# A gated cross-attention and expert layer on eight cores: transposed heads in a ring of three banks, rows of maxima in free columns of the score banks, projections by part, and batch 0's output after its last AV

### What does this kernel compute?

```python
# attention: 16 heads of 16, sequence 256, width 256, fp32
xq = layernorm(x) @ wq.T;  xk = ctx @ wk.T;  xv = ctx @ wv.T      # split into heads
scores = einsum('bhqd,bhkd->bhqk', xq, xk) / sqrt(16)
attn = softmax(where(causal, scores, -inf))
x = x + tanh(g_xattn) * (einsum('bhqk,bhkd->bhqd', attn, xv) merged @ wo.T)
# experts: 8, top 2 of softmax(gate), width 1024
h = layernorm(x);  gate_e = count_e * (sum of the top two scores)
inter_e = h @ wi.T + bi + (h @ A_e.T) @ B_e.T
out = sum_e gate_e * (relu(inter_e) @ w2.T + bo)
x = x + tanh(g_ffn) * out
```

### Which lines change?

- The maxima go into rows in another way. ScalarE spreads them into every second column of `max_cols`, whose other columns are zero (`spread_maxima`, between the two exponentials of a step), TensorE transposes them with two instructions (`transpose_maxima`), within the odd steps of sc from 3 on, into columns 384 to 511 of the banks of S, and VectorE adds them into q's rest from there (`take_rows`). Only the last group has a step R of its own. S has two pairs of banks, (0,1) and (2,3).
- The transposed heads have banks one by one: head j of pair k takes bank 4, 5 or 7 in turn (up to pair 8, then 4 and 5, or 0 and 1 for pairs 11, 13 and 15), and the exponential is one instruction for each head, 128x384.
- The second column set of wk_hi and wq_hi is copied by GpSimd (`second_columns`), the rests of both sets are made by VectorE (`doubled_rests`). The projections of k and q are steps for each part, and v of batch 0 comes after sc 0. WARM_UP is 20.
- The ten splits are steps of the list, spread until ahead of sc 13's exponential.
- `oT` of batch 0, both, follow sc 15 directly (the last AV of that batch stands ahead of it), in banks 7 and 6; `wo` of batch 0 comes after the first AV of batch 1.
- In the feed-forward part `down 0 1` comes ahead of x2T 1, `m1 1` comes after `base 1 0`, `base 1 1` ahead of up1, and the last up2 ahead of the first down of batch 1.

```diff
-WARM_UP = 24
+WARM_UP = 20
...
-    ("kh", 0), ("xT", 0), ("k", 0), ("q", 0), ("v", 0), ("kh", 1),
+    ("part", "k", 0, (0, 0)), ("xT", 0), ("part", "k", 0, (1, 0)), ("k", 0), ("part", "q", 0, (0, 0)), ("part", "q", 0, (1, 0)),
+    ("q", 0), ("part", "k", 1, (0, 0)), ("part", "k", 1, (1, 0)),
...
-    if kind in ("S", "ST"):
-        return ((0, 1), (2, 3), (4, 5))[fill[1] % 3 if kind == "S" or fill[1] < 12 else 1 + fill[1] % 2]
+    if kind == "S" or kind == "R":
+        return ((0, 1), (2, 3))[fill[1] % 2]
+    if kind == "ST":
+
+        k, j = fill[1:]
+        return (ST_RING[(2 * k + j) % 3] if k < 9 else j if k in (11, 13, 15) else 4 + j,)
...
-        return (((7, 7), (5, 6))[b][fill[2]],)
+        return (((7, 6), (5, 6))[b][fill[2]],)
...
+            def transpose_maxima(u, dst):
+                pe.wait_ge(max_cols_ready, u + 1)
+                for t in range(T):
+                    last = nc.tensor.transpose(dst[:, t, :], max_cols[:, u % 2, t, :], ident[:])
+                return last
...
-                elif kind == "R":
...
-                    for t in range(T):
-                        for j in range(4):
-                            last = mm(ps[HSLOT * j:HSLOT * (j + 1), t * P:(t + 1) * P], neg_max[:, quad, j, t:t + 1].to_broadcast([P, HSLOT]),
-                                      ident[:], start=(t == 0), stop=True, skip_group_check=True)
...
+                copy(max_cols[:, u % 2].rearrange("p t (j r c) -> p (t j) r c", j=4, c=2)[:, :, :, 1],
+                     neg_max[:, quad].rearrange("p t j -> p (t j)").unsqueeze(2).to_broadcast([P, T * 4, HD])).then_inc(max_cols_ready, 1)
...
-                        wait_full(act, ("ST", k))
-                        dst = probs[:, u % PSLOTS, j0 * 3 * P:(j0 + 2) * 3 * P].rearrange("p (j t) -> p j t", j=2)
-                        nc.scalar.activation(dst, pair_of(("ST", k)), ACT.Exp, scale=SCALE).then_inc(taken[nth(("ST", k))[0]], 1)
+                        for j in range(2):
+                            if j == 1:
+                                spread_maxima(s[1])
+                            fill = ("ST", k, j)
+                            wait_full(act, fill)
+                            nc.scalar.activation(probs[:, u % PSLOTS, (j0 + j) * 3 * P:(j0 + j + 1) * 3 * P], ps_of(fill)[:, 0:3 * P],
+                                                 ACT.Exp, scale=SCALE).then_inc(taken[nth(fill)[0]], 1)
...
+            def take_rows(u, fill):
+
+                quad, _ = heads_of(2 * u)
+                low = q2_lo[:, quad, :].rearrange("p (t c) -> p t c", t=T)
+                v.scalar_tensor_tensor(out=low, in0=low, scalar=parity[:, 0:1], in1=rows_place(fill), op0=ALU.mult,
+                                       op1=ALU.add).then_inc(taken[nth(fill)[0]], 1)
+
+            def doubled_rests(n):
+                _, dst, stage = weights[n]
+                dve.wait_ge(w_hi, n + 1)
+                v.tensor_tensor(into_half(dst[1], 0), as_staged(stage), into_half(dst[0], 0), ALU.subtract)
+                dve.wait_ge(second_hi, n + 1)
+                v.tensor_tensor(into_half(dst[1], 1), as_staged(stage), into_half(dst[0], 1), ALU.subtract).then_inc(doubled_lo, 1)
```

More of the change, by code:

```diff
@@ L126, in fills_of @@
     if kind == "sc":
-        return [(name, n) for name, n in (("S", step[1]), ("ST", step[2])) if n is not None]
-    if kind in ("kh", "k", "q"):
-        return [(kind[0], b, m) for m in range(2)]
+        return [("S", n) for n in step[1:2] if n is not None] + [("ST", k, j) for k in step[2:3] if k is not None for j in range(2)]
+    if kind == "part":
+        return [(step[1], step[2], m) for m in range(2)]
+    if kind in ("k", "q"):
+        return [(kind, b, m) for m in range(2)]
     if kind == "base":
@@ L142 @@
 DOWN_BANKS = ((4,), (6, 5))
-NO_FILL = ("out", "warm", "ln2", "first", "second", "bias")
+NO_FILL = ("out", "split", "X", "warm", "ln2", "first", "second", "bias")
 FILL_AT, _count, _last = {}, {}, {}
@@ L534, in step @@
                 kind, b = s[0], s[1]
-                if kind in ("ln2", "first", "second", "bias", "raw", "out"):
+                if kind in ("X", "split", "ln2", "first", "second", "bias", "raw", "out"):
                     return
@@ L678, in step @@
                     return
+                if kind == "split":
+                    split_weight(FFN_PIECES[s[1]])
+                    return
                 if kind == "sc":
@@ L895, in step @@
                     return
-                if kind in ("kh", "warm", "v", "AV", "raw", "up1", "base", "down"):
+                if kind in ("part", "split", "warm", "X", "v", "AV", "raw", "up1", "base", "down"):
                     return
                 if kind == "R":
-                    u = s[1]
-                    quad, _ = heads_of(2 * u)
-                    wait_taken(dve, s)
-                    v.scalar_tensor_tensor(out=q2_lo[:, quad, :], in0=q2_lo[:, quad, :], scalar=parity[:, 0:1], in1=max_rows[:, u % 2, :],
-                                           op0=ALU.mult, op1=ALU.add).then_inc(rows_ready, 1)
+                    wait_full(dve, s)
+                    take_rows(s[1], s)
                     return
@@ L1071, in _ @@
                     split_weight(AB)
-                if s[0] == "sc" and s[1] is not None and 1 <= s[1] <= len(FFN_PIECES):
-                    split_weight(next(pieces))
                 step(s)
```

153 lines of the change are left out of this document (88 added, 65 removed), and 24 rows, old and new, of the table STEPS.

### What does the profiler show before the change?

The page is one execution under the profiler, slowest core; times in us unless marked ns, Lnnn a source line. Parts: engine busy times, 40 slices in busy tenths (PEclk is TensorE's granted clock), DMA queues, the critical chain, the costliest instruction groups (busy, mean ns, idle before and its releaser), DMA issues.

```text
span 119.8 us, 2800 instructions; the slowest of 8 cores (116.4 to 119.8 us)
## 1 busy us (share of the span) xinstructions
PE 107.4 (90%) x1102; PEld 86.3 (72%) x1102; DVE 77.4 (65%) x216; ACT 55.2 (46%) x101; POOL 51.0 (43%) x74
## 2 busy tenths in 40 slices
PE   5983999998989799989959999999999799999991
PEld 2333999996745555647637549899998699999990
DVE  2465079897277767867425846955788995763552
ACT  4086097165456888668631631045454101455300
POOL 7019919189369999825520400002504400044400
PEclk9999599999999999999999999999999999999999
DMA  2799995200000000000000000000000000002002
GB/s 87 175 232 317 339 302 172 55 0 0 0 0 5 0 8 0 5 3 0 5 0 0 5 0 0 0 0 5 0 0 0 0 8 0 0 3 85 5 0 88
DMA packets 5229, 5.70 MB, mean 48 GB/s; under 512 B 864, under 2 KB 4832, under 8 KB 5216
## 3 DMA queue, kind: packets, MB, share of 16 engines
q1 hardware_dynamic: 5216, 5.52, 15.3%
HBM read 5.00 MB, written 0.52 MB: 46 GB/s over the span
## 4 chain that ended last, share of the span: by engine, by line
PE 73%; DVE 9%; ACT 6%; DMA 4%; POOL 3%; issue 3%; SPq 0%; ACTq 0%
PE psum L429 33%; PE psum L449 9%; PE psum L517 6%; PE psum L582 5%; DMA early<-in_wkT 4%; PE psum L525 4%; PE psum L423 4%; PE psum L530 4%; PE psum L567 3%; POOL wk_lo L1022 3%; PE psum L556 2%; PE psum L593 2%; ACT wk_hi L657 2%; DVE key L833 2%; ACT early L694 1%
## 5 line engine op out<-in xcount | busy, mean ns | idle before, releaser
L1050 POOL TENSOR_TENSOR h_lo<-late,h_hi 128x512 fp32r<-128x512 f32 x7 | 9.0, 1291 | 35.4 <-DVE h_hi L977 35.4
L752 ACT ACTIVATE late<-psum,bi_sb 128x256 f32<-128x256 f32 x32 | 12.9, 472 | 18.9 <-PE psum L429 18.8
L881 DVE TENSOR_REDUCE neg_max<-psum 128x2 f32<-128x256 f32 (+1 forms) x32 | 16.3, 552 | 5.1 <-PE psum L530 4.8
L1045 POOL TENSOR_SCALAR_AFFINE_SELECT early<-early 128x256 f32<-128x256 f32 x32 | 12.8, 423 | 12.4 <-ACT early L694 12.4
L694 ACT ACTIVATE early<-psum 128x768 f32<-128x768 f32 x16 | 13.0, 810 | 8.4 <-PE psum L517 8.1
L423 PE MATMUL psum<-zeros 128*128 128x512 bf16 x42 | 12.3, 435 | 1.3 <-DVE zeros L983 1.3
L517 PE MATMUL psum<-q,k_hi_lo 32*128 32x256 f32 (+1 forms) x64 | 9.0, 296 | 2.0 <-ACT early L694 1.9
L973 DVE TENSOR_TENSOR late<-late 128x512 f32<-128x512 f32 x8 | 6.0, 744 | 7.2 <-ACT late L752 6.1
L517 PEld LDWEIGHTS psum<-q,k_hi_lo 32*128 32x128 f32 x64 | 6.4, 182 | 5.8 <-issue 5.7
L525 PE MATMUL psum<-k_hi_lo,q 32*128 32x128 f32 (+1 forms) x64 | 9.7, 325 | 0.3 <-issue 0.3
L429 PE MATMUL psum<-a_hi,wb_hi 128*128 128x256 f32 x32 | 9.2, 289 | 0.3 <-DVE a_lo L967 0.3
(11 more groups left out here) (159 smaller groups left out, 299.7 us busy)
## 6 DMA issues: line engine op xcount, KB each, us to landing
...
```

The source lines that it names most:

```text
L752: last = nc.scalar.activation(dst[:, i, :], ps[:, i * SEQ:(i + 1) * SEQ], ACT.Relu, bias=bi_sb[:, c:c + 1])
L881: last = v.tensor_reduce(neg_max[:, quad, j0:j0 + 2, t], pair_of(fill)[:, :, P * t:P * (2 * t + 1)], AX.X, ALU.max, negate=True)
L1045: p_.affine_select(out=blk, in_=blk, pattern=[[0, 2], [1, P]], compare_op=ALU.is_ge, fill=0.0, base=0, channel_multiplier=-1).then_inc(mas ...
L1050: p_.tensor_tensor(h_lo[:, slots_of(n), :], hidden[:, n % HSLOTS], h_hi[:, slots_of(n), :], ALU.subtract).then_inc(h_ready, 1)
```

### How fast was the old version?

| what | us |
|---|---|
| median of 3 runs | 120.62 (120.49 to 121.03) |
| the profiled execution | 121.62 |
| its span on core 4, the slowest | 119.8 |
| spans of the eight cores | 116.4 to 119.8 |
| TensorE busy on core 4 | 107.4 |
| VectorE, ScalarE, GpSimd busy | 77.4, 55.2, 51.0 |

### Faster or slower?

Faster: a run takes 6.1% less time than it did.

The changed kernel takes 113.66 us (median of 4 runs, 113.25 to 114.02); the kernel before, run beside it, 120.83 (120.49 to 122.2). The ratio is 0.9386, with an interval of 0.9304 to 0.9468. The forecast was 113.9. The profiled execution took 113.25 us, with spans of 110.4 to 111.4 us. Times left out in what follows are those of a second, slower state, in which some cores show a lower granted clock: three executions of e4 (114.55 to 115.12) and one each of e5 (117.14) and e7 (123.68). The size is as forecast, but step 1 of the forecast got its share for a reason that the runs do not bear out.

What follows compares the result with a forecast made beforehand. TensorE's order of work bounds the kernel nearly everywhere, except two stretches. Gains 3.0 + 2.4 + 1.7 - 0.2 + 0.8 = 7.7 take the span from 119.8 to 112.1; with 1.8 outside it 113.9 us, range 111.0 to 117.5.

Steps and rivals of the forecast that it cites:

- step 1: Start up to sc 5: GpSimd's subtractions behind ScalarE go, VectorE's chain sets the pace; -3.0 us (ends -5.1 and -1.0).
- The one block of 1.3: Start: one wait of 1.3 us for GpSimd's copy of wq, charged among VectorE's subtractions.
- The warm-up "at nothing": Start: warm-up shorter by 4 matmuls (0.85 us), costed at nothing since VectorE is later than TensorE.
- Step 2: Scores, sc 5 to the end of sc 15: 16.9 us instead of 19.3, with waits of 1.2; -2.4 us.
- rival B: Scores stay bound by ScalarE and the ring of single banks gives nothing: 116.3 us; chance 0.13.
- Step 3: End of sc 15 to wo of batch 0: nT's copies hidden, -1.7 us; then wo to x2T, +0.2.
- Step 4: Feed-forward part: the wait ahead of m1 goes, -0.8 us; new waits there counted as nothing.
- A: Start: subtractions on VectorE are cheap, 0.69 us as for plain operands: 111.8 us; chance 0.2.
- C: Start: VectorE's queue as late as GpSimd's was, and the scores still bound by ScalarE: 118.3 us; chance 0.05.
- D: Start and scores: TensorE waits in small pieces, falls to 1.2 GHz for long, slower than before (128); chance 0.04.

Runs made afterwards that it cites:

- e4: Changed kernel with both column sets of wq copied by ScalarE and four warm-up matmuls ahead of k's second part: 112.44 us, ratio 0.9333.
- e5: Changed kernel with head j of a pair always in bank 4 + j, no ring of three banks: 115.93 us, ratio 0.9588.
- e7: Changed kernel with the steps between sc 15 and wo of batch 0 in about the old order: 114.26 us, ratio 0.9465.
- e1: Changed kernel with the split of wk and wq undone (ScalarE copies both column sets, GpSimd subtracts): 113.58 us, ratio 0.942.
- e9: Changed kernel with TensorE's order of the start put back to the old one, weights as changed: 117.3 us, ratio 0.9708.
- e8: Changed kernel with the feed-forward order of before: 113.61 us, ratio 0.9419.

### Why the forecast held, and where it didn't

**Step 1, the start: the step that failed.** sc 5 moved from 36.03 to 32.65 on the slowest cores, -3.4 where -3.0 was forecast, but the path was wrong: "I follow VectorE" and "TensorE is never later in this". From k's second part to the maxima of sc 3 at 30.58 core 1's chain holds nothing but TensorE's own instructions, and core 0's the same from q of batch 0 (13.03) on. VectorE's first maxima were done at 23.38, not 24.0, and it waited for ScalarE's q (1.25 us) on the way; its subtractions of wq took 1.07, not 1.21. The one block of 1.3 was charged to VectorE; on six cores it fell on GpSimd's copy, which stretched by over 2 us and kept GpSimd on the path. The split is worth 0.5 us in the new order (e1). On the median core sc 5 moved by 1.8 us only (26.23 + 7.12 to 23.80 + 7.74): 0.9 ahead of q of batch 1 and 0.9 behind it, v counted alike in both. Of the first 0.9, 0.5 is the split; the 0.4 left over go to the order and the rest of the change, which no run tells apart. The second 0.9, with the rows of maxima gone from between the steps, was not taken apart either.

The other 1.6 us of the slowest core's gain is no saving of work. Core 4 started q of batch 1 2.6 us behind its median (28.85 against 26.23), core 1 now 1.0 (24.80 against 23.80). Core 4's 2.6 are 1.2 at k's second part (12.22 against 11.04) and 1.4 behind it, where it ran at half clock (16.63 us to q of batch 1 against 15.23); core 1's 1.0 are 0.4 and 0.6. I had written that an early core's gain "is given up again, as VectorE's chain from xn on is the same on every core". The stages say the contrary: what a core is late at q of batch 1 it is late at the end, and the slowest core sets the time.

**The warm-up "at nothing".** Also wrong: "even at half clock" TensorE "would only lose what it now waits". Core 1 ran at 0.50 to 0.72 of its clock in each us from 11 to 15 and took 13.96 us from k's second part to q of batch 1; core 6, whose GpSimd copy was as quick, took 12.41. That is 1.5 us that nothing hid, and core 1 ended last. In e9, where TensorE then waits for wv_lo, the same half clock cost next to nothing on cores 1 and 3; so the reasoning holds only where such a wait follows. Whether the four warm-up matmuls that were removed matter for it wasn't tried.

**Step 2, the scores: right in what bounds them, with sizes off that cancel.** 16.81 us against 16.9. The waits were 0.4 instead of 1.2: those for ScalarE, 0.15 at sc 7 and 0.5 at sc 13 to 15, didn't come, only the one for the rows ahead of sc 7 did. The work took 16.4 instead of 15.7. A pair of transposes takes 0.37, not 0.22; the mask behind it is 0.1 shorter, so 0.27 for each of six, +0.3 in all. The rest is the steps without transposes, 1.03 to 1.05 each and not 0.99, and the filler, 0.39. The exponential took 491 ns as estimated, the spreading of the maxima 325 instead of 280. e5 shows that the ring is what keeps rival B away: without the third bank 2.2 us come back.

**Step 3: -2.4 instead of -1.7.** In the sum of 6.35 the output transposes took 0.87 for both (1.3 forecast), nT 0.44 (0.6), the fillers 1.40 (1.62), the small transposes 0.37 (0.22): together 0.66 less, which is 5.71. nT's copies were hidden as said; with the old order they end a wait again, +1.5 (e7). From wo to x2T it is +0.33 on the median core, not +0.2: the last AV waits for the last pair's exponential and mask, a chain that I hadn't followed.

**Step 4: -0.43 instead of -0.8.** The wait ahead of m1 went, 0.8. About half was given back further on, where the forecast had put the new waits at nothing: at the rank-16 term's rest and the last relu (0.3 and 0.2 in the table of waits); e8 puts the 0.8 back and takes 0.5 away; some 0.1 of the 0.43 isn't accounted for.

**The rivals.** A: subtractions at 0.69 are refuted (1.02 to 1.22), and e1 shows that cheap ones would have had little to give. B and C: no wait for ScalarE in the scores, and the stage is 2.5 us shorter. D: half clock came on one core, for some 3 us ahead of the scores, and cost 1.5.

The sum -7.7 stood against -8.4 on the slowest cores: -3.4, -2.5, -2.4, +0.5 and -0.65 by the two chains. On the median cores it is -6.8. That 113.9 and 113.66 are so near is in part luck: step 1's size holds 1.6 us of how late core 4 had been. From median to median of the runs the gain is 7.2 us (120.83 to 113.66), less than the 7.7 forecast; from the profiled execution before, from which the forecast counted, to the one after it is 8.4.
